# First normalised rows turned by VectorE squares and a trip through memory, in a fixed-order transformer kernel

### What is the reference?

```python
# x: (8, 1024, 128); DEPTH = 6, HEADS = 8
mod = (silu(c) @ wmod).reshape(8, 6, 1, -1)
h = layernorm(x) * (1 + ca) + sa
for i in range(DEPTH):
    xn = layernorm(h, ln1_w[i], ln1_b[i])
    q, k, v = xn @ wq[i], xn @ wk[i], xn @ wv[i]       # split into 8 heads of 16
    q, k = softmax(q, over the 16 of a head), softmax(k, over the 1024 rows)
    context = einsum('bhnd,bhne->bhde', k, v)
    h = einsum('bhnd,bhde->bhne', q, context) @ wo[i] + bo[i] + h
    xn = layernorm(h, ln2_w[i], ln2_b[i])
    h = leaky(xn @ w1[i]) @ w2[i] + h                  # hidden width 512
x = x + ga * h
# then a gated feed-forward with 4-bit rounding of x, weights and hidden rows
x = x + gb * fp4_ffn(layernorm(x) * (1 + cb) + sb)
```

### What was edited?

`turn_norm1` is gone. In its place `block_n` transposes the squares on VectorE, `send_n` and `fetch_n` move them through memory into `norm1_raw`, and `first_norm_t` reads that instead of `S0`. The normalised rows have three buffers, not two. The exponential of q is written over its input (`q_shift` is gone). To make room, some buffers share memory with others. The lists of all engines are put in a new order, and the preparation of weights and biases is done in earlier steps.

```diff
-        norm1 = [norm1_0, norm1_1]
+        norm1 = [norm1_0, norm1_1, norm1_2]
+        NB = len(norm1)
...
+            def send_n(i):
+                sp.wait_ge(n_blocks_ready, i + 1)
+                after(sp, norm1_raw_ready, 16 * QB * (i - 1))
+                sp.dma_start(n_away[i % 2], n_blocks).then_inc(n_blocks_away, 16)
+
+            def fetch_n(i):
+                sp.wait_ge(n_blocks_away, 16 * (i + 1))
+                after(sp, norm1_t_ready, i)
+                squares = n_away[i % 2].rearrange("(n r) (j k) -> j r n k", n=QB, j=QB)
+                for j in range(QB):
+                    sp.dma_start(norm1_raw[32 * j:32 * (j + 1), :].rearrange("r (n k) -> r n k", n=QB),
+                                 squares[j]).then_inc(norm1_raw_ready, 16)
...
             def items(v):                                   # SyncE
-                if v + 4 < B:
-                    load_rest(v + 4)
-                if on(v - 1): send_q(v - 1)
-                if on(v - 1): fetch_q(v - 1)
-                if on(v): send_k(v)
-                if on(v): fetch_k(v)
+                if 4 <= v + 3 < B:
+                    load_rest(v + 3)
+                if on(v - 1): fetch_n(v - 1)
+                if on(v - 3): fetch_q(v - 3)
+                if on(v - 2): send_k(v - 2)
+                if on(v): send_n(v)
+                if on(v - 2): fetch_k(v - 2)
+                if on(v - 2): send_q(v - 2)
...
-            def turn_norm1(i):
-                pe.wait_ge(norm1_ready, i + 1)
-                after(pe, x_mid_ready, i - 1)
-                after(pe, q_shifted, i)
-                for t in range(T):
-                    last = nc.tensor.transpose(tile(S0, t), tile(norm1[i % 2], t), identity[:, :])
-                last.then_inc(t1_done, 1)
...
             def product_q(i):
...
+                after(pe, q_shifted, i)
+                after(pe, x_mid_ready, i - 1)
...
             def items(v):                                   # TensorE, the new list
+                if on(v - 3): first_mlp(v - 3, 0)
+                if on(v - 3): first_mlp(v - 3, 1)
+                if on(v - 2): attend(v - 2)
+                if on(v - 3): first_mlp(v - 3, 2)
+                if on(v - 3): first_mlp(v - 3, 3)
+                if on(v): product_k(v)
+                if on(v - 3): first_mlp(v - 3, 4)
+                if on(v - 3): first_mlp(v - 3, 5)
+                if on(v - 4): second_mlp(v - 4, 4)
+                if on(v - 4): second_mlp(v - 4, 5)
+                if on(v - 3): first_mlp(v - 3, 6)
+                if on(v - 3): first_mlp(v - 3, 7)
+                if on(v - 4): second_mlp(v - 4, 6)
+                if on(v - 4): second_mlp(v - 4, 7)
+                if on(v): product_q(v)
+                if on(v - 1): product_z(v - 1)
+                if on(v - 2): turn_norm2(v - 2)
+                if on(v - 3): second_mlp(v - 3, 0)
+                if on(v - 1): context(v - 1)
+                if on(v - 3): second_mlp(v - 3, 1)
+                if on(v - 3): second_mlp(v - 3, 2)
+                if on(v - 1): context_out(v - 1)
+                if on(v - 3): second_mlp(v - 3, 3)
...
             def first_norm_t(i):
-                act.wait_ge(t1_done, i + 1)
+                act.wait_ge(norm1_raw_ready, 16 * QB * (i + 1))
...
-                act.activation(norm1_t.rearrange("p (m n c) -> p n m c", m=T, n=QB), S0[:, :].rearrange("p (n m c) -> p n m c", m=T, n=QB),
+                act.activation(norm1_t.rearrange("p (a m c) -> p a m c", a=2, c=32), norm1_raw.rearrange("p (m a c) -> p a m c", a=2, c=32),
                                ACT.Identity, scale=layer_col(LN1W, i // B), bias=layer_col(LN1B, i // B)).then_inc(norm1_t_ready, 1)
...
             def exp_q(i):
                 act.wait_ge(q_shifted, i + 1)
-                after(act, q_prob_ready, i)
-                act.activation(q_exp, q_shift, ACT.Exp).then_inc(q_exp_ready, 1)
+                act.activation(q_exp, q_exp, ACT.Exp).then_inc(q_exp_ready, 1)
...
             def items(v):                                   # ScalarE, the new list from step 4 on
+                if on(v - 4): copy_hidden(v - 4, 3)
+                if on(v - 4): hidden_high(v - 4, 0)
+                if on(v - 4): copy_hidden(v - 4, 4)
+                if on(v - 4): copy_hidden(v - 4, 5)
                 if on(v - 1): exp_k(v - 1)
+                if on(v - 4): copy_hidden(v - 4, 6)
+                if on(v - 4): copy_hidden(v - 4, 7)
                 if on(v - 3): normalise2(v - 3, 0)
                 if on(v - 3): normalise2(v - 3, 1)
                 if on(v - 3): second_norm_high(v - 3)
                 if on(v - 1): exp_q(v - 1)
+                if on(v - 4): hidden_high(v - 4, 1)
                 if on(v - 3): copy_hidden(v - 3, 0)
+                if on(v): first_norm_t(v)
                 if on(v - 3): copy_hidden(v - 3, 1)
                 if on(v - 3): copy_hidden(v - 3, 2)
...
+            def block_n(i):
+                dve.wait_ge(norm1_ready, i + 1)
+                after(dve, n_blocks_away, 16 * i)
+                nc.vector.transpose(n_blocks.rearrange("p (j t c) -> p t j c", j=QB, t=T),
+                                    norm1[i % NB].rearrange("p (t j c) -> p t j c", j=QB, t=T)).then_inc(n_blocks_ready, 1)
...
             def items(v):                                   # VectorE, the new list without the preparations
+                if on(v - 3): inverse_q(v - 3)
+                if on(v - 3): inverse_k(v - 3)
+                if on(v - 4): add_attention(v - 4)
+                if on(v - 4): bn2_rows(v - 4)
+                if on(v - 4): moments2(v - 4)
+                if on(v - 2): max_k(v - 2)
+                if on(v - 3): block_q(v - 3)
                 if on(v): bn1_rows(v)
                 if on(v): moments1(v)
+                if on(v - 6): add_mlp(v - 6, 1)
+                if on(v - 2): block_k(v - 2)
+                if on(v - 2): max_q(v - 2)
+                if on(v - 3): affine_z(v - 3)
+                if on(v - 2): shift_q(v - 2)
+                if on(v - 3): mask_context(v - 3)
+                if on(v - 4): second_norm_low(v - 4)
+                if on(v - 3): bias_context(v - 3)
+                if on(v - 2): sum_q(v - 2)
+                if on(v): block_n(v)
+                if on(v - 5): add_mlp(v - 5, 0)
...
             def items(v):                                   # GpSimd
-                if on(v - 5): hidden_low(v - 5, 1)
-                if on(v - 2): normalise_q(v - 2)
-                if on(v - 3): root2(v - 3)
-                if on(v - 4): hidden_low(v - 4, 0)
+                if on(v - 6): hidden_low(v - 6, 1)
+                if on(v - 3): normalise_q(v - 3)
+                if on(v - 4): root2(v - 4)
+                if on(v - 5): hidden_low(v - 5, 0)
                 if on(v): root1(v)
                 if on(v): normalise1(v)
```

More of the change, by code:

```diff
@@ L92, in adaln_block @@
         minus_half = sb("minus_half", T)
-        wk_s, wq_s, wv_s, wo_s = (sb(n, 2 * D) for n in ("wk_s", "wq_s", "wv_s", "wo_s"))
-        q_blocks, k_blocks = sb("q_blocks", W)[:, :], sb("k_blocks", W)[:, :]
+        layer_w = sb("layer_w", 8 * D)
+        wk_s, wq_s, wv_s, wo_s = (layer_w[:, n * 2 * D:(n + 1) * 2 * D] for n in range(4))
+        q_blocks, k_blocks, n_blocks = (sb(n, W)[:, :] for n in ("q_blocks", "k_blocks", "n_blocks"))
+        norm1_raw = sb("norm1_raw", W)[:, :]
         QB = P // 32
-        q_away, k_away = (nc.dram_tensor(n, (2, P, W), F32, kind="Internal").ap() for n in ("q_away", "k_away"))
+        q_away, k_away, n_away = (nc.dram_tensor(n, (2, P, W), F32, kind="Internal").ap() for n in ("q_away", "k_away", "n_away"))
         MOVES = QB
         arena = sb("arena", 11 * W)
-        (k_exp_t, k_exp, q_shift, q_exp, q_prob, q_prob_t,
-         norm1_0, norm1_1, norm1_t, norm2, norm2_halves) = (arena[:, n * W:(n + 1) * W] for n in range(11))
-        norm1 = [norm1_0, norm1_1]
+        (k_exp_t, k_exp, q_exp, q_prob, q_prob_t,
+         norm1_0, norm1_1, norm1_2, norm1_t, norm2, norm2_halves) = (arena[:, n * W:(n + 1) * W] for n in range(11))
+        norm1 = [norm1_0, norm1_1, norm1_2]
+        NB = len(norm1)
         wv_all = norm2_halves[:, 0:DEPTH * D]
@@ L128, in adaln_block @@
         nmr1, nmr2, nmr0 = sb("nmr1", T), sb("nmr2", T), sb("nmr0", T)
-        cond_s = sb("cond_s", 5 * D, B)
+        cond_s = norm1_t[0:B, 0:5 * D]
         wmod_s = k_blocks[:, 0:6 * D]
@@ L137, in adaln_block @@
         f_g, f_x_hat_0, f_h_0, f_h_1 = (mod_in[:, n * HALF:(n + 1) * HALF] for n in range(4))
-        f_x_hat, f_h = [f_x_hat_0, sb("f_x_hat_1", HALF)[:, :]], [f_h_0, f_h_1]
+        f_x_hat, f_h = [f_x_hat_0, bo_rows[:, 0:HALF]], [f_h_0, f_h_1]
         f_x_q_t, f_x_q = ([halves[:, n * HALF:(n + 1) * HALF] for n in (a, a + 1)] for a in (0, 2))
@@ L143, in adaln_block @@
         f_wt = sb("f_wt", 2 * INNER + IC * D + HD)
-        f_down_gated = sb("f_down_gated", 2 * IC * D + HD)
+        f_down_gated = layer_w[:, 0:2 * IC * D + HD]
```

(92 more changed lines are left out.)

### What does the profiler show before the change?

The page is one execution under the profiler, slowest core; times in us unless marked ns, Lnnn a source line. Parts: engine busy times, 40 slices in busy tenths (PEclk is TensorE's granted clock), DMA queues, the critical chain, the costliest instruction groups (busy, mean ns, idle before and its releaser), DMA issues.

```text
span 1352.5 us, 30282 instructions
## 1 busy us (share of the span) xinstructions
PE 1212.0 (90%) x10262; PEld 945.7 (70%) x10262; DVE 1055.5 (78%) x2824; ACT 963.3 (71%) x1578; POOL 1135.0 (84%) x1133
## 2 busy tenths in 40 slices
PE   5646889999999999999999999999999946887996
PEld 3535767778887887887887788788788733455665
DVE  5579867978878888878888788787887436999983
ACT  3346667778887887887888788788788744666753
POOL 3557988888989989988988998998897689999963
PEclk8668889999999999999999999999999977899999
DMA  6133222223233333233323333333333111000000
GB/s 211 32 117 109 94 78 95 95 95 118 96 109 116 124 115 125 96 108 112 112 102 109 111 108 105 118 103 103 110 105 107 49 32 32 17 32 32 16 27 37
DMA packets 82969, 122.06 MB, mean 90 GB/s; under 512 B 8737, under 2 KB 66433, under 8 KB 82817
## 3 DMA queue, kind: packets, MB, share of 16 engines
q1 hardware_dynamic: 82816, 120.13, 26.4%
HBM read 65.57 MB, written 54.53 MB: 89 GB/s over the span
## 4 chain that ended last, share of the span: by engine, by line
PE 75%; POOL 8%; issue 7%; DVE 6%; ACT 4%; DMA 0%; DVEq 0%; POOLq 0%; ACTq 0%
PE pair L501 7%; PE pair_mlp L462 7%; PE pair_mlp L481 6%; PE ring_pair L523 6%; PE ring_pair L525 6%; PE ring_pair L524 6%; PE pair L472 5%; PE pair L452 3%; PE ring_pair L511 3%; PE pair_mlp L540 3%; PE pair_mlp L538 3%; PE pair_mlp L539 3%; PE mlp L538 3%; PE mlp L540 3%; PE mlp L539 3%
## 5 line engine op out<-in xcount | busy, mean ns | idle before, releaser
L1470 POOL TENSOR_TENSOR hidden<-hidden 128x2048 f16<-128x2048 f32 x96 | 392.9, 4092 | 57.7 <-ACT hidden L730 57.5
L723 ACT ACTIVATE hidden<-ring_pair,hidden_bias 128x512 f32<-128x512 f32 x384 | 259.5, 682 | 181.0 <-PE ring_pair L525 177.9
L730 ACT ACTIVATE hidden<-hidden 128x2048 f16<-128x2048 f32 x96 | 183.4, 1911 | 3.5
L1450 POOL TENSOR_SCALAR arena<-x_all,rstd,nmr 128x128 f32<-128x128 f32 x384 | 174.0, 473 | 9.1 <-PE pair_mlp L481 4.4
L1409 POOL TENSOR_TENSOR rstd<-ve,minus_half 128x8 f32<-128x8 f32 x104 | 171.5, 1649 | 11.1 <-DVE ve L917 6.4
L897 DVE BATCH_NORM_STATS2 bn<-x_all 128x6 f32<-128x128 f32 x832 | 168.5, 275 | 4.7 <-POOL x_all L1431 4.5
L703 ACT ACTIVATE arena<-x_all,nmr,rstd 128x128 f32<-128x128 f32 x384 | 157.0, 483 | 0.0
L538 PE MATMUL mlp<-halves,hidden 128*128 128x128 f16 x768 | 139.1, 222 | 10.6 <-issue 10.2
L523 PE MATMUL ring_pair<-arena,halves 128*128 128x512 f16 x384 | 147.1, 383 | 1.2 <-ACT hidden L723 0.8
L977 DVE TENSOR_REDUCE cols<-pair_mlp 128x1 f32<-128x1024 f32 x48 | 58.8, 1224 | 114.6 <-PE pair_mlp L462 114.5
L524 PE MATMUL ring_pair<-arena,halves 128*128 128x512 f16 x384 | 146.4, 381 | 0.0
(11 more groups left out here) (201 smaller groups left out, 3206.5 us busy)
## 6 DMA issues: line engine op xcount, KB each, us to landing
k_away<-k_blocks SPq DMA_DIRECT2D x48, 512.0 KB, 2.6
arena<-k_away SPq DMA_DIRECT2D x192, 128.0 KB, 2.8
q_away<-q_blocks SPq DMA_DIRECT2D x48, 512.0 KB, 2.6
arena<-q_away SPq DMA_DIRECT2D x192, 128.0 KB, 2.8
x_in<-in_L_attn_x SPq DMA_DIRECT2D x16, 512.0 KB, 3.7
out_x<-x_all SPq DMA_DIRECT2D x8, 512.0 KB, 2.8
hidden<-in_L_attn_w SPq DMA_DIRECT2D x1, 1536.0 KB, 8.3
hidden<-in_L_attn_w SPq DMA_DIRECT2D x6, 256.0 KB, 7.5
```

What stands on the lines that cost most here:

```text
L723: act.activation(hidden_t[:, c * W + h * HALF:c * W + (h + 1) * HALF], ring[n % 2], ACT.Prelu, bias=hidden_bias[:, b:b + 1], scale=HIDDEN_ ...
L730: act.activation(half_rows(hidden_hi, h), half_rows(hidden_t, h), ACT.Copy).then_inc(hidden_hi_ready, 1)
L1450: last = pool.tensor_scalar(tile(norm1[i % 2], t), x_all[:, bass.ds((i % B) * W + t * D, D)], rstd1[:, t:t + 1], nmr1[:, t:t + 1], ALU.mul ...
L1470: pool.tensor_tensor(half_rows(hidden_lo, h), half_rows(hidden_t, h), half_rows(hidden_hi, h), ALU.subtract).then_inc(hidden_lo_ready, 1)
```

### How fast was the old version?

| | us |
|---|---|
| median of 3 runs | 1348.88 |
| profiled execution | 1354.19 |
| its span | 1352.5 |
| TensorE busy | 1212.0 (90%) |
| GpSimd (POOL) busy | 1135.0 (84%) |
| VectorE (DVE) busy | 1055.5 (78%) |
| ScalarE (ACT) busy | 963.3 (71%) |

### What was expected?

The prediction took TensorE to bound the kernel between 300 and 1000 us. From 1348.9 us it took off 42 us for the removed transposes and added 7 us of stalls: 1314 us, range 1298 to 1338 us.

### Did it help?

Change in run time: -1.5%.

| | before | after |
|---|---|---|
| median, us | 1350.75 (4 runs, 1346.69 to 1353.44) | 1330.01 (4 runs, 1328.96 to 1330.9) |
| profiled execution, us | 1354.19 | 1329.6 |
| its span, us | 1352.5 | 1327.5 |

The ratio is 0.9849, with a 95% interval of 0.9819 to 0.9878: the change makes the kernel faster by 1.5%, 20.7 us. The forecast was 1314 us with a range of 1298 to 1338 us.

The account below looks back on a forecast made before the run.

Parts of the forecast that it names:

- TensorE sets the pace between 300 and 1000 us: Middle of the kernel: TensorE busy 100.00 of 100 us at granted clock 1.00, an item taking about 20 us.
- The transposes hold 0.88 us and not the 1.04 us of their summed spans: TensorE, per item: the eight removed transposes overlap their neighbours, so their slot on the path is 0.88 us, not 1.04.
- None of the other engines overtakes TensorE on busy time: Per item: VectorE rises from 16.4 to about 17.7 us and GpSimd keeps 17.9, both below 19.1 us.
- A stall of 0.15 us per item, 7 us in all, from full engines in a fixed order: Every item: GpSimd 94% and VectorE 92% busy in one fixed order give back about 0.15 us, 7 us in all.
- 48 items times the slot, 42 us: All 48 items: removing the TensorE transposes saves at most 48 x 0.88 = 42 us, to about 1307 us.
- The moved preparations can cost or give 5 us at the start; I count zero: First 60 us: weights and biases prepared one item earlier, ahead of the first maxima, cost or give some 5 us; counted zero.
- the way to the other side: TensorE waits over 0.9 us per item for ScalarE or GpSimd, filling grows 10 us: about 1365 us; slower, chance 0.06.

### Why was the prediction right, and which of its terms were off?

The main cause of the 20.7 us: TensorE set the pace before and sets it after, and it has lost eight transposes per item. With the same eight transposes put back on TensorE, and nothing else changed, the kernel took 1363.58 us instead of 1330.01 us, and each item 19.92 us instead of 19.09 us. That is 33.6 us gained; the rest of the change loses 12.8 us of it (1363.58 - 1350.75, the kernel with the transposes put back less the kernel before).

- "TensorE sets the pace between 300 and 1000 us": right. From 500 to 600 us it is busy for all of the time in both kernels, and eight transposes more lengthen each item by 0.83 us, back to the 19.92 us of the kernel before, though VectorE then has 88.95 where that kernel had 82.21.
- "The transposes hold 0.88 us and not the 1.04 us of their summed spans": right in kind, a little high. The slot is 19.92 - 19.09 = 0.83 us, so 0.10 us per transpose, though each one's span is 273 ns. The Trainium skill, "TensorE: Matmul & The Clock Gate", Part 4: PE-mode transpose, gives about 275 ns for a 128x128 bf16 transpose in one kernel's context. The 273 ns of the trace, in fp32, agree on the span, but in this full queue the spans overlap and the slot is what counts.
- "None of the other engines overtakes TensorE on busy time": right. VectorE was put at 17.7 us per item and has 0.9266 x 19.09 = 17.7; GpSimd was put at 17.9 and has 17.8. The copy on ScalarE was put at 1.21 us and takes 1.23 us.
- "A stall of 0.15 us per item, 7 us in all, from full engines in a fixed order": wrong. There is none. The new period is the old one less the slot, with VectorE over 92% busy and ScalarE waiting only 0.5 us in 600 us for the rows.
- "48 items times the slot, 42 us": this is the step that failed. It carried the price of the middle into the filling, where TensorE is not what holds. The removal is worth 30.2 us over the 37 periods from the tenth addition to the 47th but 3.7 us in the first ten items instead of 8.3; there TensorE is busy for only 46.88 of the first 100 us and 76.48 of the next. By the medians it is 33.6 us in all.
- "The moved preparations can cost or give 5 us at the start; I count zero": near by the tenth item (1.2 us with equal TensorE work), but the first addition of attention comes 11.6 us later, and its cause is open. The preparations are on the path: VectorE goes from 7.05 us of work on the MLP's weights without idle time into the first maximum of k. With all of them one step later the kernel took 1332.11 us; the maximum came 3.9 us earlier and the addition 2.1 us later, because a part of them then stood in front of the addition. The longer way of the rows is a second candidate: in the old order of the lists the first addition came at 109.77 us, still 17.4 us behind the kernel before. No run parts the two.
- Not foreseen: two costs of the lists at places that occur once. SyncE waited for one of two input loads, 4.40 us, with the fetches of the rows and of q's probabilities behind it, and the attention product stood for 2.0 us: one period of 21.3 us. With the loads in two steps this period was 19.1 us. And GpSimd's list kept the first units of the last phase at their old step although its hidden halves had moved by one, so the last item's second half stood behind a unit that waited 2.78 us. With these units one step later the end behind the last addition was 287.2 us instead of 293.0 us. Of the 9.4 us that the rest of the change costs by the spans, these two are 1.9 and 4.8 us.
- "The new order could make TensorE wait", the way to the other side: the opposite holds. In the new order TensorE waits only in the one long period, and the order hides the new way of the rows. With the new way in the old order the kernel took 1581.5 us, each item 24.9 us on average, with ScalarE waiting 4.3 us per item for the transfers.

So 1314 us was 16 us too low: 42 - 33.6 = 8.4 us because the slot was counted for 48 items, 12.8 us for the other parts of the change (1363.58 - 1350.75), less the 7 us of stalls that did not come, and 1.9 us because the kernel before was at 1348.88 us in the forecast and at 1350.75 us beside the kernel after. That the sum came so near is in part luck: the 7 us were set aside for stalls that did not occur, and they covered costs in one period and at the end that the forecast did not have, and at the start, which it put at nothing.

### What carries over to other kernels?

Where one engine is busy for all of the time in a stage, work taken off it gave its slot in the queue, start to next start, per item (0.83 us here), and the engine that took it over was filled past 92% at no cost to the pace, with lists that hide the longer way. Count the items by stage, though: in the filling another chain holds, and only the regular periods paid in full (3.7 us in the first ten items, not 8.3). After a reordering, look at each place that occurs once (a wait in the queue that now carries hot transfers, the seam to the next phase) and move it along with the rest.

### What did the runs show of the hardware?

A VectorE instruction took four times its length while GpSimd worked beside it. The two timelines of the kernel after, VectorE and GpSimd:

```profile
100.14 1.06 DVE L1105 TENSOR_SCALAR f_wt<-mod_out 128x1024 f32<-128x1024 f32 x1
101.12 2.84 DVE L1107 TENSOR_SCALAR mod_out<-mod_out 128x1024 f32<-128x1024 f32 x1
```

```profile
98.29 2.36 POOL L1451 TENSOR_TENSOR x_all<-x_all,mod_in 128x1024 f32<-128x1024 f32 x1
100.79 2.61 POOL L1454 TENSOR_TENSOR x_all<-x_all,mod_in 128x1024 f32<-128x1024 f32 x1
```

The second of VectorE's took 0.68 us in the kernel before; here it takes 2.84 us and ends at 103.96 us, 0.56 us behind the end of GpSimd's product. The preparation of the MLP's weights shows it too. VectorE makes their low halves in six instructions. In the kernel before they took 4.09 us, and GpSimd's normalised rows beside them 5.43 us, where 3.45 us is what these rows take in the kernel after at 52.75 us. In the kernel after the six took 7.05 us, beside two GpSimd products:

```profile
81.46 4.09 DVE L1158 SCALAR_TENSOR_TENSOR halves<-hidden,downs,halves 128x512 f16<-128x512 f32 x6
```

```profile
57.40 7.05 DVE L1180 SCALAR_TENSOR_TENSOR halves<-hidden,downs,halves 128x512 f16<-128x512 f32 x6
```

The Trainium skill, "GPSIMD Engine Reference", Specifications, says that the two engines share their SBUF interfaces and contend when VectorE runs in a two-port mode or has two SBUF inputs. The weight halves have two inputs in SBUF, and their rows agree; of the first instruction no row shows the mode. No run isolated it.

Stores and fetches got slower with a third stream, without a cost to the pace: by the medians the store of k's squares takes 4.1 us to land where it took 2.6 us, that of q's 2.9 us where it took 2.6 us, and the fetches 3.4 to 3.5 us where they took 2.8 us, at a DMA share of 0.55 instead of 0.32.
